# Row scatters beside a matrix inverse: two lanes, each waiting for the landing of its predecessor

## The chip, the core and the metric

The kernel runs on one core of a Trainium2 chip. The core has five engines with queues of their own: TensorE (PE; its weight loads are shown as PEld), VectorE (DVE), ScalarE (ACT), GpSimd (POOL) and SyncE (SP, which here only issues transfers), and 16 DMA engines that all queues share. The metric is the device time of one execution in microseconds (us).

## The reference, cut to what matters

Two transformer layers follow each other. The first (causal attention over 2 x 2048 tokens of 256 channels, then a small expert network) is not touched. The second has a Nyström attention, for which 32 matrices of 64 x 64 (2 sequences x 16 heads) are inverted by an iteration, and a mixture of 16 experts, of which each token uses 4:

```python
def iterative_inv(mat, n_iter=6):
    ...
    for _ in range(n_iter):
        KV = jnp.matmul(K, V)
        V = jnp.matmul(0.25 * V, 13 * I - jnp.matmul(KV, 15 * I - jnp.matmul(KV, 7 * I - KV)))
    return V
...
tidx, tw = _route(x, router_weight, e_bias)          # 4 experts and 4 weights of every token
g = jnp.einsum('th,eih->tei', x, gate_w)
u = jnp.einsum('th,eih->tei', x, up_w)
h = jax.nn.silu(g) * u
yo = jnp.einsum('tei,ehi->teh', h, down_w)
routed = jnp.einsum('te,teh->th', combine, yo)       # combine: tw at tidx, else 0
```

The kernel does not multiply every token by every expert. It copies the row of each token four times into a table in DRAM (`slots`), sorted by expert, and each expert then reads its own tiles of 128 rows.

## The kernel before

The second layer runs as a row of blocks, one after the other: `join_and_project`, `landmarks`, `kernel3`, `inverse`, `kernel1`, `experts`. At the end of a block all engines meet: each closes its own queue (records named COMPARE_BRANCH, where it still waits for a semaphore, and DRAIN), POOL waits for all the others and then lets all engines into the next block.

`inverse` has two jobs. The first is the iteration: TensorE multiplies (L1764), ScalarE and VectorE take the products back out (L1789, L1862), and a last product with the values (L1778) is copied to `W` (L1792). VectorE has, ahead of its part of the iteration and between its first steps, the counting that finds out at which row of `slots` each copy of a token belongs (`place`, ended by the semaphore `place_ok`).

The second job is POOL's. There are N = 4096 tokens, which lie as 32 tiles of 128 rows in `xrows`, 256 numbers and 16 more for a tag each, 272 x 4 B = 1088 B a row. One scatter (L1648, an indirect DMA issued on POOL's own queue) sends one tile of 128 rows to the places in `slots`. Four copies of 32 tiles make 128 scatters; the first `EARLY = 64` of them are issued in `inverse`, in two rounds k = 0, 1 of 32, and the other 64 in `kernel1` (a few ahead of each step's normalisation). Each round begins with an iota (L1731) that writes the tags of that copy into `xrows`; the second round's iota therefore waits until all scatters of the first have read it, by the semaphore `sent`, to which every scatter adds 16 when it has landed. At the end of the block POOL waits until `sent` has all 64.

```python
                if k:
                    pool.wait_ge(sent, 16 * k * NR)
                ...
                for t in range(min(NR, early - k * NR)):
                    if k == 0 and t % (NR // 2) == 0:
                        pool.wait_ge(rows_in[t // (NR // 2)], 16)
                    scatter(nc, slots_dram, place[:, k, t:t + 1], xrows[:, t, :]).then_inc(sent, 16)
            pool.wait_ge(sent, 16 * early)
```

The order on each engine is that of the code; nothing is scheduled by a planner. In `kernel1` POOL's first steps build an identity and a mask (`k_hm`), from which VectorE makes `k_kbd` (L2042), which TensorE's first product there (L1981) needs; SP loads the experts' weights from the block's start.

Of the kernel before, what the change touches and what calls it, by code (L numbers as in the profile page):

```python
# [80 lines left out]
def wait(eng, sem, value):  # L81

    if not (isinstance(value, int) and value <= 0):
        eng.wait_ge(sem, value)
# [1562 lines left out]
def scatter(nc, dst, index, src):  # L1647
    return nc.gpsimd.indirect_dma_start(out=dst, out_offset=bass.IndirectOffsetOnAxis(ap=index.bitcast(U32), axis=0), in_=src,  # L1648
                                        in_offset=None)


def inverse(nc, KTb, Vb, VTb, tbd, W, comb, rank, picked, place, share, owner, rows_dram, xrows, slots_dram, early, TOPK, NPR, ITERS,
# [7 lines left out]
    sem = lambda name: nc.alloc_semaphore(name=name)  # L1660
# [6 lines left out]
    NR, E = comb.shape[1], comb.shape[2]  # L1667
# [13 lines left out]
    placef = sb("r_placef", [P, TOPK, NR])  # L1681
    before = sb("r_before", [1, NT, E])
    ownerf = sb("r_ownerf", [1, NT])
    consts, counted, taken, place_ok, tag_ok, sent = (sem(f"r_{n}") for n in ("consts", "counted", "taken", "place_ok", "tag_ok", "sent"))
    chain_p = sem("r_chain_p")
    pm = ps("i_pm", [P, 2 * NG, 4 * P])
    pq = pm[:, :, 0:4 * M].rearrange("p b (k m) -> p b k m", m=M)
# [4 lines left out]
    with nc.Block() as block:  # L1692

        @block.sync
        def _(sp):
            for i in range(2):
                half = slice(i * NR // 2, (i + 1) * NR // 2)
                sp.dma_start(xrows[:, half, 0:C], rows_dram.rearrange("(n p) c -> p n c", p=P)[:, half]).then_inc(rows_in[i], 16)

        @block.gpsimd  # L1700
        def _(pool):
            nc.gpsimd.memset(eye[:], 0.0).then_inc(id0, 1)
            for h in range(2):
                pool.wait_ge(id0, h + 1)
                nc.gpsimd.affine_select(out=eye[:], in_=eye[:], compare_op=ALU.not_equal, fill=1.0, base=-h * M,
                                        pattern=[[-1, M]], channel_multiplier=1).then_inc(id0, 1)
            pool.wait_ge(id0, 3)
            for i, v in enumerate((7.0, 15.0, 13.0)):
                nc.gpsimd.tensor_scalar(eyes[:, i, :], eye[:], v, None, ALU.mult).then_inc(eye_ok, 1)
            step = Steps(pool, chain_p)  # L1710

            step(nc.gpsimd.memset(below[:], 1.0))
            step(nc.gpsimd.affine_select(out=below[:], in_=below[:], compare_op=ALU.is_gt, fill=0.0, base=0,
                                         pattern=[[1, P]], channel_multiplier=-1))
            step(nc.gpsimd.memset(ones[:], 1.0))
            step(nc.gpsimd.memset(one_e[:], 1.0))
            step(nc.gpsimd.memset(keep[:], 1.0))
            step(nc.gpsimd.memset(keep[:, :, 0:1], 0.0))
            step(nc.gpsimd.iota(fours[:], pattern=[[P, NR]], base=0, channel_multiplier=0))
            step(nc.gpsimd.iota(tiles_i[:], pattern=[[1, NT]], base=0, channel_multiplier=0))  # L1720
            step(nc.gpsimd.tensor_copy(steps_[:], fours[:]))
            nc.gpsimd.tensor_copy(tiles_f[:], tiles_i[:]).then_inc(consts, 1)

            nc.gpsimd.memset(xrows[:, :, C:], 0.0).then_inc(tag_ok, 1)
            pool.wait_ge(place_ok, 1)
            pool.wait_ge(tag_ok, 1)
            for k in range(-(-early // NR)):

                if k:
                    pool.wait_ge(sent, 16 * k * NR)  # L1730
                nc.gpsimd.iota(xrows[:].bitcast(I32)[:, :, C:C + 1], pattern=[[P * TOPK, NR], [1, 1]], base=k,  # L1731
                               channel_multiplier=TOPK).then_inc(tag_ok, 1)
                pool.wait_ge(tag_ok, k + 2)
                for t in range(min(NR, early - k * NR)):
                    if k == 0 and t % (NR // 2) == 0:
                        pool.wait_ge(rows_in[t // (NR // 2)], 16)
                    scatter(nc, slots_dram, place[:, k, t:t + 1], xrows[:, t, :]).then_inc(sent, 16)
            pool.wait_ge(sent, 16 * early)

        @block.tensor  # L1740
        def _(pe):
# [623 lines left out]
def two_layers(nc, x, Wq, bq, Wk, bk, Wv, bv, gamma, beta, Wr, br, W1, b1, W2, b2, w_qkv, w_proj, router_wT, e_bias,  # L2365
# [41 lines left out]
    with nc.cleanup_on_exit():  # L2407
        with ExitStack() as layer:
# [4 lines left out]
            with ExitStack() as lm:  # L2413
# [6 lines left out]
                with ExitStack() as k23:  # L2420
                    s2 = lambda name, shape: k23.enter_context(nc.sbuf_tensor(name, shape, F32))
                    comb = s2("comb", [P, N // P, E])
                    rank = s2("r_rank", [P, 2, N // P, E])
                    picked = k23.enter_context(nc.sbuf_tensor("r_picked", [P, N // P, E], BF16))
                    tbd = s2("tbd", [P, NPR, 32])
                    k2T, inv, invT = (s2(n, [P, NPR, P]) for n in ("k2T", "inv", "invT"))
                    stacked = [a[:].rearrange("p n c -> p (n c)")[:, 0:NPR * M].rearrange("p (n m) -> p n m", m=M) for a in (k2T, inv, invT)]
                    with ExitStack() as kv:
                        s3 = lambda name, shape: kv.enter_context(nc.sbuf_tensor(name, shape, F32))
                        V1 = s3("V1", [P, B, NPR // B, T // P, 32])  # L2430
                        QL, KL = (s3(n, [P, B * C // P, M]) for n in ("QL", "KL"))
                        qbd = s3("qbd", [P, NPR, P])
                        with ExitStack() as c:
                            join_and_project(nc, flat(x), xn, att, ffn, gamma, beta, x1, rows_dram, turned, w_qkv, router_wT, QT, KT, V1,
                                             QL, KL, comb, (k2T, inv, invT, qbd), B, T, C, M, c)
                        with ExitStack() as c:
                            k2 = c.enter_context(nc.sbuf_tensor("k2", [P, NPR, P], F32))
                            landmarks(nc, QL, KL, qbd, KS, k2, *stacked, T, M, DA, NPR, c)
                        with ExitStack() as c:
                            kernel3(nc, qbd, KT, V1[:].rearrange("p b q t e -> p (b q) t e"), tbd, e_bias, comb, rank, picked, GROUPS,  # L2440
                                    TOP_GROUPS, TOP_K, SCALE, T, M, NPR, c)
                    with ExitStack() as c:
                        inverse(nc, *stacked, tbd, W, comb, rank, picked, place, share, owner, rows_dram, xrows, slots, EARLY, TOP_K, NPR, ITERS, c)
# [43 lines left out]
```

## Time and profile before

| what | value |
|---|---|
| median of three timed runs | 2433.9 us (2431.24 to 2438.53) |
| the profiled execution's own time | 2437.13 us |
| its span, first to last instruction | 2435.1 us |
| `inverse`, from POOL's first memset to the next block's first step | 1793.0 to 1908.4 us |
| POOL's scatters in it, first to last start | 1816.3 to 1900.3 us |
| `kernel1` | 1908.4 to 2066.5 us |
| `experts` | 2066.5 us to the end |

The profile gives times from the span's start. On the timeline a row is a start, a duration, engine, line, operation, and in brackets how long the engine was idle before it and what ended that. For a scatter the duration is the time in which POOL writes the descriptors of the transfer; the transfer lands after that. The view of one line also lists what an engine's sequencer did at it (a `q` behind the engine's name), among it the DRAIN of a block's end. The view of one tile gives the time from a DMA's issue to its landing.

### The profile page before, as it was taken

The numbers are of one execution on the slowest core, as the hardware profiler recorded it, in microseconds if no ns is written. First come the engines' busy times: TensorE is split into PE (matmuls) and PEld (weight loads), VectorE is DVE, ScalarE is ACT, GpSimd is POOL, SyncE is SP. The second block draws the span as 40 slices with busy tenths as digits, with TensorE's granted clock in tenths as the row PEclk, the third lists the DMA queues.
The fourth block names the chain that finished last, engine by engine and source line by source line (L and its number), as shares of the span: only waits on it lengthen the run. The fifth ranks groups of instructions, "written<-read, shape, count | busy, mean of one in ns | idle before, by whom it ended". The sixth has DMA issues, their size and how long they took to land. (4 is left out here: it accounts for less than half of the span.)

```text
span 2435.1 us, 36664 instructions
## 1 busy us (share of the span) xinstructions
PE 1925.7 (79%) x12991; PEld 1022.9 (42%) x12991; DVE 1624.5 (67%) x3949; ACT 967.6 (40%) x1831; POOL 487.1 (20%) x555
## 2 busy tenths in 40 slices
PE   0009996989999999999999915876868687999976
PEld 0006662133333333333333203554548465888843
DVE  8974446978778787878786059836745597344455
ACT  1103331056665666666666811224533254323200
POOL 1220002100000000000000023101127687566600
PEclk9999996589999999999999967889989899999998
DMA  2126656730202020111200055300022533455575
GB/s 84 35 75 219 219 181 203 254 92 1 80 1 79 6 74 23 58 42 39 59 22 10 1 173 185 118 35 1 1 86 106 202 129 117 156 168 170 173 268 182
DMA packets 170580, 251.29 MB, mean 103 GB/s; under 512 B 18946, under 2 KB 140674, under 8 KB 168738
## 3 DMA queue, kind: packets, MB, share of 16 engines
q1 hardware_dynamic: 137666, 171.20, 22.2%
q0 software_dynamic: 20064, 65.16, 7.2%
q10 hardware_dynamic: 12672, 12.58, 1.5%
q8 instruction: 108, 1.77, 0.3%
q14 instruction: 70, 0.57, 0.1%
HBM read 124.49 MB, written 124.01 MB: 102 GB/s over the span
## 5 line engine op out<-in xcount | busy, mean ns | idle before, releaser
L942 ACT ACTIVATE c_prob<-c_pst 128x512 f32<-128x512 f32 (+1 forms) x1152 | 585.6, 578 | 431.6 <-PE c_pst L897 225.2
L971 DVE TENSOR_REDUCE c_mx<-c_pf 128x1 f32<-128x512 f32 x768 | 498.8, 684 | 45.0 <-PE c_pf L872 43.2
L872 PE MATMUL c_pf<-c_ka,c_qa 97*128 97x512 bf16 (+3 forms) x1280 | 444.0, 375 | 59.3 <-DVE c_mx L971 25.2
L897 PE MATMUL c_pst<-c_qa,c_ka 100*128 100x512 bf16 (+3 forms) x1280 | 418.6, 352 | 15.2 <-ACT c_prob L942 5.4
L913 PE MATMUL c_po<-c_prob,c_vh 128*32 128x512 f32 (+3 forms) x2560 | 290.1, 539 | 0.0
L968 DVE CUSTOM_DVE_ANT_0 c_spare<-c_pf,c_cut 128x128 f32<-128x128 f32 (+3 forms) x512 | 240.9, 483 | 66.6 <-PE c_pf L872 66.0
L872 PEld LDWEIGHTS c_pf<-c_ka,c_qa 97*128 97x128 bf16 x1280 | 124.2, 98 | 304.6 <-DVE c_mx L971 166.2
L897 PEld LDWEIGHTS c_pst<-c_qa,c_ka 100*128 100x128 bf16 x1280 | 123.4, 98 | 286.5 <-ACT c_prob L942 209.2
L857 POOL DMA_DIRECT2D s_att<-c_att x8 | 4.3, 537 | 929.0 <-DVE c_att L1005 929.0
L1648 POOL DMA_INDIRECT s_parts<-x_yr,x_tags x144 | 139.4, 968 | 87.4 <-DVE x_yr L2326 64.6
L2214 PE MATMUL x_ps<-x_gu,x_xs 128*128 x576 | 137.7, 382 | 0.0
L1648 POOL DMA_INDIRECT s_slots<-x_rows,place x128 | 127.5, 996 | 35.4 <-issue 27.6
L262 PE MATMUL ln_pk<-ln_ident,ln_st 128*32 128x128 f32 x1 | 0.4, 372 | 167.0 <-DVE ln_st L322 167.0
L2312 DVE TENSOR_TENSOR x_h<-x_ps,x_sg 128x256 f32<-128x256 f32 x72 | 30.5, 424 | 144.4 <-ACT x_sg L2283 144.4
L2214 PEld LDWEIGHTS x_ps<-x_gu,x_xs 128*128 128x128 f32 x576 | 105.0, 192 | 11.6
L901 PE MATMUL c_pst<-c_negk,c_idb 128*128 128x128 bf16 x512 | 99.0, 222 | 0.0
L993 DVE COPY c_osb<-c_po 128x512 f32<-128x512 f32 x32 | 21.9, 685 | 102.2 <-PE c_po L913 102.2
L913 PEld LDWEIGHTS c_po<-c_prob,c_vh 128*32 128x32 f32 x2560 | 54.9, 108 | 74.9 <-issue 48.9
L2250 PE MATMUL x_ps<-x_xT,x_gu 128*128 128x512 f32 x128 | 64.0, 649 | 22.3 <-DMA x_xT<-s_turned 22.2
L1171 PE MATMUL d_pT<-d_ident,qbd 128*128 128x128 f32 x64 | 12.5, 359 | 86.0 <-DVE qbd L1240 86.0
L2276 ACT COPY x_xs<-x_ps 128x512 f32<-128x512 f32 x72 | 42.2, 585 | 86.2 <-PE x_ps L2203 86.1
L1473 PE MATMUL t_p<-x_rows,t_qst 128*128 128x512 f32 x128 | 62.2, 631 | 17.1 <-POOL t_qst L1456 8.2
(341 smaller groups left out, 3029.1 us busy)
## 6 DMA issues: line engine op xcount, KB each, us to landing
s_slots<-c_zero POOLq DMA_DIRECT2D x6, 3264.0 KB, 12.6
x_xr<-s_slots SPq DMA_DIRECT2D x72, 272.0 KB, 2.7
x_rows<-s_parts SPq DMA_DIRECT2D x8, 2048.0 KB, 8.6
c_qa<-s_qs SPq DMA_DIRECT2D x32, 384.0 KB
c_ka<-s_ks SPq DMA_DIRECT2D x32, 384.0 KB
s_vs<-b_va SPq DMA_DIRECT2D x32, 256.0 KB, 3.5
c_vh<-s_vs SPq DMA_DIRECT2D x8, 1024.0 KB, 13.5
s_qs<-b_parts SPq DMA_DIRECT2D x16, 384.0 KB, 3.0
```

Source lines behind the costliest of these rows:

```text
L872: nc.tensor.matmul(pf[:, i % NF, 0:kn], qa[0:R0, s, hh, qt * P:(qt + 1) * P], ka[0:R0, s, hh, k0:k0 + kn], start=True, stop=True).then_inc ...
L897: mm = nc.tensor.matmul(pst[:, u % NS, at:at + qn], ka[0:R1, s, hh, kt * P:(kt + 1) * P], qa[0:R1, s, hh, qb * QB + q0:qb * QB + q0 + qn], ...
L901: mm = nc.tensor.matmul(pst[:, u % NS, at:at + P], idb[:], negk[:], start=False, stop=True)
L913: mm = nc.tensor.matmul(po[HV * h:HV * h + HV, q0:q0 + qn], vh[:, s, kt, h, :], prob[:, a % NP, h, at:at + qn], start=(kt == 0), stop=(a i ...
L942: nc.scalar.activation(prob[:, g % NP, hh, 0:w], pst[:, u % NS, 0:w], ACT.Exp).then_inc(exp_ok, 1)
L968: nc.vector.tensor_tensor_reduce(spare[:, j % 2, 0:kn], pf[:, a % NF, 0:kn], cut[:, W1 - kn:], 1.0, 0.0, ALU.add, ALU.max, mx[:, fh, qt, p ...
L971: nc.vector.tensor_reduce(mx[:, fh, qt, part:part + 1], pf[:, a % NF, 0:kn], AX.X, ALU.max).then_inc(max_ok, 1)
L1473: mm = nc.tensor.matmul(p3[:, i * HT // 2:(i + 1) * HT // 2], qst[:, r % 2], KT[:, bass.ds(bm, 1), i * HT // 2:(i + 1) * HT // 2][:, 0], s ...
L1648: return nc.gpsimd.indirect_dma_start(out=dst, out_offset=bass.IndirectOffsetOnAxis(ap=index.bitcast(U32), axis=0), in_=src, in_offset=None)
L2214: mm = nc.tensor.matmul(pgu[:, m % 2, i, :], xs[:, m % 2, i, k, :], gu[:, k, bass.ds(e, 1), :].rearrange("p o n -> p (o n)"), start=(k == ...
L2250: mm = nc.tensor.matmul(pg[:, q % 2, i, :], gu[:, k, E + e, i * I:(i + 1) * I], xT[:, c % 2, k, :], start=(k == 0), stop=(k == K - 1))
L2276: nc.scalar.copy(xs[:, n % 2], pT[:, n % 2]).then_inc(xs_ok, 1)
```

## The change

The one semaphore `sent` becomes two. Scatter n (counted over both rounds) adds to `sent[n % 2]` and, ahead of its issue, waits until the scatters of its lane that came before it have all landed. The iota of the second round and the block's end wait for both.

```diff
-    consts, counted, taken, place_ok, tag_ok, sent = (sem(f"r_{n}") for n in ("consts", "counted", "taken", "place_ok", "tag_ok", "sent"))
+    consts, counted, taken, place_ok, tag_ok = (sem(f"r_{n}") for n in ("consts", "counted", "taken", "place_ok", "tag_ok"))
+    sent = [sem(f"r_sent{i}") for i in range(2)]
...
                 if k:
-                    pool.wait_ge(sent, 16 * k * NR)
+                    for i in range(2):
+                        pool.wait_ge(sent[i], 16 * k * NR // 2)
...
-                    scatter(nc, slots_dram, place[:, k, t:t + 1], xrows[:, t, :]).then_inc(sent, 16)
-            pool.wait_ge(sent, 16 * early)
+                    n = k * NR + t
+
+                    wait(pool, sent[n % 2], 16 * (n // 2))
+                    scatter(nc, slots_dram, place[:, k, t:t + 1], xrows[:, t, :]).then_inc(sent[n % 2], 16)
+            for i in range(2):
+                pool.wait_ge(sent[i], 16 * early // 2)
```

`wait` leaves out a wait for zero, so the first scatter of each lane has none. No instruction that computes or issues is added, removed or moved on any engine. On POOL, at the start of the scatters, there stands before (`r_rows_in0` and `r_rows_in1` tell that the two halves of `xrows` are loaded, `r_tag_ok` that the tags are written):

```order
L1724 MEMSET x_rows 128x32x16
L1731 IOTA x_rows 128x32 [waits r_tag_ok,c_filled]
L1648 DMA s_slots<-x_rows,place 18432x272 [waits r_rows_in0,r_tag_ok]
L1648 DMA s_slots<-x_rows,place 18432x272 x15
L1648 DMA s_slots<-x_rows,place 18432x272 [waits r_rows_in1]
```

and in the changed kernel:

```order
L1725 MEMSET x_rows 128x32x16
L1733 IOTA x_rows 128x32 [waits r_tag_ok,c_filled]
L1648 DMA s_slots<-x_rows,place 18432x272 [waits r_rows_in0,r_tag_ok]
L1648 DMA s_slots<-x_rows,place 18432x272
L1648 DMA s_slots<-x_rows,place 18432x272 [waits r_sent0]
L1648 DMA s_slots<-x_rows,place 18432x272 [waits r_sent1]
```

A run of 15 scatters that waited for nothing has become scatters that wait in turn for one of the two semaphores; from the third on every scatter has such a wait. At the end of the block, still on POOL, there stands before:

```order
L1648 DMA s_slots<-x_rows,place 18432x272 [waits r_tag_ok]
L1648 DMA s_slots<-x_rows,place 18432x272 x31
L1692 UNCONDITIONAL_BRANCH [waits r_sent]
L1938 UNCONDITIONAL_BRANCH [waits barrier_Pool_Activation_PE_DVE_SP_gather]
L41 MEMSET k_ident 128x128
```

and in the changed kernel:

```order
L1648 DMA s_slots<-x_rows,place 18432x272 [waits r_sent0]
L1648 DMA s_slots<-x_rows,place 18432x272 [waits r_sent1]
L1693 UNCONDITIONAL_BRANCH [waits r_sent1,r_sent0]
L1944 UNCONDITIONAL_BRANCH [waits barrier_Pool_Activation_PE_DVE_SP_gather]
L41 MEMSET k_ident 128x128
```

The block's end waits for two semaphores in place of one, and behind it the order is the same.

## Rows read from the trace of the kernel before

**Rows 1.** The page: span.

```profile
span 2435.1 us, 36664 instructions
```

**Rows 2.** Chain that ended last, its earliest piece: start us, us, what.

```profile
2066.48 2.59 DMA x_xr<-s_slots
```

**Rows 3.** Stretches: length; busy (count) of PE, PEld, DVE, ACT, POOL; PEclk, DMA share, GB/s.

```profile
1816.00:1902.00 86.00, 74.70 (x2240) 73.16 (x2240) 40.07 (x83) 26.65 (x69) 64.30 (x65) 0.91 0.29 106
1905.00:1908.00 3.00, 0.00 (x0) 0.00 (x0) 0.00 (x0) 0.00 (x0) 0.00 (x0) 0.50 0.00 0
1912.00:1920.00 8.00, 6.56 (x28) 4.35 (x30) 5.75 (x6) 1.78 (x2) 6.18 (x7) 0.50 0.96 298
```

**Rows 4.** Line L1692, the end of `inverse`: duration ns min/median/max, first and last start.

```profile
L1692 PEldq DRAIN  x1: 787/787/787, 1900.6 to 1900.6; - x1
L1692 ACTq DRAIN  x1: 14/14/14, 1902.2 to 1902.2; - x1
L1692 POOLq COMPARE_BRANCH  x1: 38/38/38, 1902.8 to 1902.8; - x1
L1692 POOLq DRAIN  x1: 5290/5290/5290, 1902.9 to 1902.9; - x1
```

**Rows 5.** Timeline of all engines at the end of `inverse`.

```profile
1901.38 0.58 ACT L1792 COPY W<-i_pm 128x512 f32<-128x512 f32 x1 [2.16 <-PE i_pm L1778]
...
1908.45 0.20 POOL L41 MEMSET k_ident<- 128x128 f32 x1 [7.19 <-POOLq L1692]
...
1909.70 2.50 DVE L2042 TENSOR_TENSOR k_kbd<-KS,k_hm 128x512 f32<-128x512 f32 x4 [14.16 <-POOL k_hm L1945]
...
1912.25 1.65 PE L1981 MATMUL k_p<-k_kbd,QT 64*128 64x256 f32 x6 [10.91 <-DVE k_kbd L2042]
```

**Rows 6.** Timeline of POOL, the scatters of `inverse`.

```profile
1815.47 0.26 POOL L1731 IOTA x_rows<- 128x32 int32 x1 [16.66 <-DVEq L1845]
1816.27 1.10 POOL L1648 DMA_INDIRECT s_slots<-x_rows,place  x1 [0.54 <-POOL x_rows L1731]
...
1837.13 3.00 POOL L1648 DMA_INDIRECT s_slots<-x_rows,place  x1 [0.30 <-issue]
...
1858.12 0.96 POOL L1648 DMA_INDIRECT s_slots<-x_rows,place  x1 [0.30 <-issue]
1860.61 0.25 POOL L1731 IOTA x_rows<- 128x32 int32 x1 [1.53 <-DMA s_slots<-x_rows,place]
1861.13 0.99 POOL L1648 DMA_INDIRECT s_slots<-x_rows,place  x1 [0.28 <-POOL x_rows L1731]
...
1900.30 0.96 POOL L1648 DMA_INDIRECT s_slots<-x_rows,place  x1 [0.30 <-issue]
```

**Rows 7.** Tile s_slots from 1985 to 2056 us, in `kernel1`: issue to landing.

```profile
DMA to landing us min/median/max: 2.4/2.5/3.6
```

**Rows 8.** Timeline of all engines in `experts`: a scatter released by VectorE.

```profile
2256.05 0.69 DVE L2326 COPY x_yr<-x_ps 128x512 f32<-128x512 f32 x1
...
2257.01 0.97 POOL L1648 DMA_INDIRECT s_parts<-x_yr,x_tags  x1 [0.81 <-DVE x_yr L2326]
```

**Rows 9.** Line L1918, the end of `kernel1`: columns as in rows 4.

```profile
L1918 POOLq DRAIN  x1: 7265/7265/7265, 2055.8 to 2055.8; - x1
```

**Rows 10.** Timeline of POOL at the end of `kernel1`.

```profile
2046.54 1.01 POOL L1648 DMA_INDIRECT s_slots<-x_rows,place  x1 [0.17 <-issue]
2047.85 0.96 POOL L1648 DMA_INDIRECT s_slots<-x_rows,place  x1 [0.30 <-PE k_pt L1992]
...
2053.99 3.76 POOL L1964 TENSOR_TENSOR k_en<-k_e,k_rs 128x1024 f32<-128x1024 f32 x2 [1.39 <-DVE k_rs L2059]
```

**Rows 11.** Line L787, the end of the first layer's attention: columns as in rows 4.

```profile
L787 POOLq DRAIN  x1: 797/797/797, 1416.5 to 1416.5; - x1
```

## The prediction, made before the changed kernel ran

> **What bounds the kernel now.** I began with the page: the span is 2435.1 us [rows 1], and the profiled execution took 2437.13 us, so 2.0 us lie around the span. The chain that ended last begins, as the view gives it, at 2066.48 us [rows 2], which is after `inverse`, so it does not say what ends that block. For this I read the block's end, line L1692. Of the engines that work there, TensorE closes its queue at 1900.6 us, and ScalarE, whose copy to `W` is the last step of the iteration, at 1902.2 [rows 4, 5]. POOL still waits for the last landing until 1902.8, and then its DRAIN takes 5.29 us [rows 4]. The next block starts at 1908.45, released by POOL alone [rows 5]. So the iteration is not what ends the block; POOL's chain is: 64 scatters, the last landing, the DRAIN. It ends some 6 us after the others have closed their queues (1908.2, the DRAIN's end, against 1902.2), and every microsecond that it grows moves the start of `kernel1`: POOL's mask, VectorE's `k_kbd` behind it and TensorE's first product behind that stand in a row [rows 5], and SP's loads wait at the same barrier.
>
> How tight the scatters lie: the second round's first starts at 1861.13 us and its last, 31 later, at 1900.30 [rows 6], a pitch of 39.17 / 31 = 1.264 us: 0.96 us of writing descriptors and 0.30 us between two. A pair of them takes 2.527 us. When one lands is seen at the two places where POOL waits for it: the last scatter of the first round starts at 1858.12 and the iota that waits for its landing at 1860.61, 2.49 us later; the last of all starts at 1900.30 and the wait for it ends at about 1902.8, 2.5 us later [rows 4, 6]. In `kernel1` the same scatters land after 2.4 us at least, 2.5 in the middle and 3.6 at most [rows 7]. So a scatter lands 2.4 to 2.5 us after its start, and less than two pitches: already before the change two are in flight, hardly ever three. The bound that the change names is nearly met by the engine's own pace, and its price hangs on tenths of a microsecond.
>
> **The change part by part.** The order of instructions stays the same; what is new is a wait ahead of 62 of the 64 scatters. Behind a waiting scatter on POOL's queue there are only the next scatters, the second round's iota and the block's end. Nobody in `inverse` waits for POOL meanwhile; the block's end does.
>
> A scatter that waits starts at the landing of its lane's predecessor plus a release. The trace has two rows of a scatter that carries a wait and was held up by it: behind the iota of the second round it starts 0.28 us after the iota's end [rows 6], and in `experts` VectorE ends at 2256.05 + 0.69 = 2256.74 and the scatter starts at 2257.01, 0.27 us later, though POOL had been idle for 0.81 us [rows 8]. I take 0.28. For the landing I take 2.45 us, between the least of 2.4 and the 2.49 at the iota, in which that one's own release is still contained. A lane then takes 2.45 + 0.28 = 2.73 us from scatter to scatter, against the 2.527 us that the pair takes now. POOL is still busy with the other lane's scatter for 0.96 us and free again 0.2 us ahead of the release, so the lane and not the pitch decides. A round of 32 has 15 such steps in each lane, two rounds 30: 30 x (2.73 - 2.527) = 30 x 0.203 = 6.1 us.
>
> From both sides: with a landing of 2.40 it is 30 x 0.153 = 4.6 us; with 2.49 and a release of 0.30, the gap between scatters that wait for nothing, 30 x 0.263 = 7.9 us. Now and then a landing is late; a few like the 3.6 of rows 7, 1.1 us each, would add up to 2 us more, since a lane has no slack to take them in. The scatter that took 3.00 us [rows 6] holds up everything behind it today as well and costs nothing new. Two semaphores in place of one at the iota and at the end cost a record of POOL's sequencer each, like the 0.04 us one at the block's end [rows 4]: nothing that counts.
>
> What a landing costs can also be had from the Trainium skill (DMA: Bandwidth & Descriptors, "Anatomy of one DMA — SWDGE (gpsimd) path"): a transfer from POOL's queue has about 2.0 us of fixed time, most of it the receipt of the last write, and beyond that its bytes at 436 GB/s. For 128 x 1088 B this is an estimate of 2.32 us, and the sum by it would be 30 x (2.32 + 0.28 - 2.527) = 2.2 us; the rows have 2.4 to 2.5, and go before it. The rule speaks against the change as such: who waits for each landing pays that receipt each time.
>
> The DRAIN of 5.29 us stays. It is not a wait for landings, since the last was in at 1902.8 [rows 4]. In `kernel1`, where the last two scatters start at 2046.54 and 2047.85, POOL's last work ends at 2053.99 + 3.76 = 2057.75 and the DRAIN at 2055.8 + 7.27 = 2063.1 [rows 9, 10], again 5.3 us after it, though scatters went out there two at a time with other work between. So the spacing of the scatters does not set it.
>
> After the block everything moves as one piece: `kernel1` and `experts` begin at barriers, and their transfers are issued behind these. TensorE's granted clock is no term: in the idle stretch it is at 0.50, the lower of its two levels (1.2 GHz), from 1905 on, and still so when the work of `kernel1` has begun [rows 3]; a pause that is 6 us longer begins and ends at the same level.
>
> So the sum: 2437.13 + 6.1 = 2443.2 us for an execution like the profiled one. That one lies 3.2 us above the median of the runs, 2433.9; on the median's scale the forecast is **2440.0 us**, 0.25% more.
>
> **The rivals.** *A: the wait never binds.* If a scatter is made ready while it waits, it could start right at the landing, as the iota did: 2.49 us after the start of its predecessor, release included, is less than 2.527. Then the change does nothing, since it asks for what is so already: 2434 us, 2435 with a few late landings. Against it are the two rows with 0.28 us, the one in `experts` above all, where there was time to make ready. That an instruction is decoded and put into a queue ahead of its semaphores, and goes to the processors only when these are there, is what the Trainium skill says (Perfetto Trace Analysis, "DMA Instruction — SWDGE (GPSIMD)"); by that A would be expected, unless the 0.28 us lie behind that queue, as the rows have it.
>
> *B: the release costs more.* The very first scatter starts 0.54 us after the iota's end (1816.27 - 1815.73) [rows 6]; it waits for two semaphores. Were this the price of a wait for a landing too, the sum would be 30 x (2.45 + 0.54 - 2.527) = 13.9 us: 2447.8 us, clearly slower. It decides from a release of 2.527 + 7.3 / 30 - 2.45 = 0.32 us on. Against it: in all but three places the changed scatters have one wait each, and where POOL had been idle in `experts` the release took 0.27.
>
> *C: the DRAIN shrinks.* Where POOL had issued few transfers it was 0.80 us [rows 11]. With that, 6.1 - 4.5 = 1.6 us remain: 2435.5 us. Against it is the end of `kernel1`. Even with A, 2437.13 - 4.5 would be only 4.5 us, 0.2%, to the good.
>
> **How the numbers follow.** A measurement of this kernel can tell about 0.3%, 7.3 us, from no change. The forecast's own case has 0.61: 0.45 for 4.6 to 7.3 us, and 0.16 for more, by the upper bound and late landings. A has 0.14, B 0.14, C 0.07, and 0.04 are left for a gain of over 7.3 us that I can't name, as nothing in the block's end is long enough. Slower by over 0.3%: 0.16 + 0.14 = 0.30; within: 0.45 + 0.14 + 0.07 = 0.66; faster: 0.04. For the range I go from A, 2434 less 2 us for the spread of runs, to the forecast's upper bound with late landings, 2433.9 + 7.9 + 2 = 2444, and on towards B, to 2447.
>
> **What would show it.** Between two scatters of POOL the idle time should be 0.30 and about 0.50 us in turn, or 0.40 each, the second named as ended by a DMA to `s_slots`; the pitch should be 1.36 us; the last scatter should start 6 us after 1900.30, and the DRAIN behind it still be 5.3 us; the stretch from there to the end should be as long as before. An unchanged pitch of 1.264 would speak for A, one over 1.39 for B, a DRAIN under 4 us for C. If the scatters are later and the end is not, the barrier was not the path.

## The result, and the profile after

| | before | after |
|---|---|---|
| median (six runs each, side by side) | 2434.31 us (2431.24 to 2438.53) | 2461.42 us (2460.28 to 2464.66) |
| ratio, 95% interval | | 1.0114 [1.0101, 1.0127] |
| the profiled execution | 2437.13 us | 2458.07 us |

The change makes the kernel 27 us slower, 1.1%. The forecast was 2440.0 us with a range up to 2447: the sign was right, the size was missed by a factor of more than four.

The end of `inverse` (line L1693 of the changed kernel, columns as in rows 4) first:

```profile
L1693 PEldq DRAIN  x1: 787/787/787, 1901.2 to 1901.2; - x1
L1693 ACTq DRAIN  x1: 14/14/14, 1902.7 to 1902.7; - x1
L1693 POOLq COMPARE_BRANCH  x1: 38/38/38, 1926.3 to 1926.3; - x1
L1693 POOLq DRAIN  x1: 5295/5295/5295, 1926.4 to 1926.4; - x1
```

Beside [rows 4], TensorE and ScalarE close their queues 0.5 to 0.6 us later than before. POOL does so 23.5 us later, with the same DRAIN of 5.3 us behind it. The timeline of all engines at that place answers to [rows 5]:

```profile
1901.94 0.59 ACT L1798 COPY W<-i_pm 128x512 f32<-128x512 f32 x1 [2.15 <-PE i_pm L1784]
...
1931.98 0.20 POOL L41 MEMSET k_ident<- 128x128 f32 x1 [7.25 <-POOLq L1693]
...
1933.24 2.50 DVE L2048 TENSOR_TENSOR k_kbd<-KS,k_hm 128x512 f32<-128x512 f32 x4 [37.28 <-POOL k_hm L1951]
...
1935.79 1.65 PE L1987 MATMUL k_p<-k_kbd,QT 64*128 64x256 f32 x6 [33.89 <-DVE k_kbd L2048]
```

VectorE's idle time ahead of `k_kbd` grew from 14.16 to 37.28 us and TensorE's from 10.91 to 33.89: nothing absorbs the wait. `kernel1` then lasts as long as before; the chain that ended last begins at its end, as in [rows 2], and the page gives the span:

```profile
span 2456.0 us, 36668 instructions
```

```profile
2090.80 2.79 DMA x_xr<-s_slots
```

The account of the two profiled executions, after against before: up to the first scatter -0.75 us (1815.52 against 1816.27), from there to the start of `kernel1` 116.46 against 92.18, **+24.3**, `kernel1` 158.8 against 158.0, +0.8, and from there to the end 365.2 against 368.6, -3.4. Together 20.9. The medians differ by 27.1. The last piece changes from one execution to the next: it was 362.3 us in the run without waits (2427.1 - 2064.78) and 368.3 in the one with one lane (2539.3 - 2170.94), both below. What has to be explained is the 24.3.

The groups of POOL's instructions by line show it in one row each. The kernel before, from 1785 to 1909 us (line engine op tile, count, busy us and mean ns, idle us just before them and what ended it):

```profile
L1648 POOL DMA_INDIRECT s_slots<-x_rows,place x64 | 64.1, 1001 | 19.7 <-issue 18.9 <-POOL x_rows L1731 0.8
```

and the changed kernel, from 1785 to 1932 us:

```profile
L1648 POOL DMA_INDIRECT s_slots<-x_rows,place x64 | 64.0, 1001 | 43.6 <-DMA s_slots<-x_rows,place 37.1 <-issue 5.5 <-POOL x_rows L1733 1.0
```

The scatters themselves cost what they did; 43.6 - 19.7 = 23.9 us of idle time are new, nearly all of it ended by a landing. How it is spread shows on POOL's timeline, which answers to [rows 6]:

```profile
1815.52 1.11 POOL L1648 DMA_INDIRECT s_slots<-x_rows,place  x1 [0.54 <-POOL x_rows L1733]
...
1856.20 0.96 POOL L1648 DMA_INDIRECT s_slots<-x_rows,place  x1 [0.30 <-issue]
1859.61 0.96 POOL L1648 DMA_INDIRECT s_slots<-x_rows,place  x1 [2.45 <-DMA s_slots<-x_rows,place]
1860.87 0.96 POOL L1648 DMA_INDIRECT s_slots<-x_rows,place  x1 [0.30 <-issue]
1863.88 0.96 POOL L1648 DMA_INDIRECT s_slots<-x_rows,place  x1 [2.05 <-DMA s_slots<-x_rows,place]
1865.14 0.96 POOL L1648 DMA_INDIRECT s_slots<-x_rows,place  x1 [0.30 <-issue]
1867.97 0.96 POOL L1648 DMA_INDIRECT s_slots<-x_rows,place  x1 [1.86 <-DMA s_slots<-x_rows,place]
...
1903.64 0.96 POOL L1648 DMA_INDIRECT s_slots<-x_rows,place  x1 [0.46 <-DMA s_slots<-x_rows,place]
1904.91 0.96 POOL L1648 DMA_INDIRECT s_slots<-x_rows,place  x1 [0.32 <-DMA s_slots<-x_rows,place]
1906.33 0.96 POOL L1648 DMA_INDIRECT s_slots<-x_rows,place  x1 [0.46 <-DMA s_slots<-x_rows,place]
...
1923.77 0.96 POOL L1648 DMA_INDIRECT s_slots<-x_rows,place  x1 [0.32 <-DMA s_slots<-x_rows,place]
```

There are two regimes. From 1903.64 on 15 steps take 20.13 us, a pitch of 1.342, with 0.46 and 0.31 us of idle time in turn: what the prediction described. Ahead of that, while the iteration runs, POOL stands still time and again for longer: for 0.75 to 1.36 us up to 1849 us, and for up to 2.45 us after that. Carried over all 62 waits, the calm regime would have cost 62 x (1.342 - 1.264) = 4.8 us. The long waits are the other 19 us or so.

What differs between the regimes shows in the DMA view (queue, kind: packets, MB, share of 16 engines' time). The changed kernel from 1843 to 1903 us:

```profile
q0 software_dynamic: 1488, 4.32, 19.7%
q8 instruction: 13, 0.21, 1.4%
```

and from 1903 to 1926 us, where it has no row for q8:

```profile
q0 software_dynamic: 816, 2.37, 27.7%
```

Queue q0 is the scatters', 48 packets each. Queue q8 brings instructions, in packets of 0.21 MB / 13 = 16 KB, and in this block it is active only while TensorE works through the iteration's thousands of small products. This gave the theory that I tested, **F** (for fetches): a scatter is spread over 16 DMA engines and has landed when the last of them is done; a 16 KB packet of instructions on one of these holds up that engine's share. The kernel before has such packets too, but its scatters wait for nobody.

### The profile page after: what moved, and what is told of

Read it like the earlier page. It is cut to its first block and busy times, and to the rows that moved or that the text cites. A ratio compares the mean times of both kernels' runs of the same rounds, so it can differ in the third digit from the quotient of the medians.

```text
span 2456.0 us, 36668 instructions
## 1 busy us (share of the span) xinstructions
PE 1925.2 (78%) x12991; PEld 1024.3 (42%) x12991; DVE 1624.4 (66%) x3949; ACT 968.3 (39%) x1831; POOL 487.9 (20%) x555
## 5 line engine op out<-in xcount | busy, mean ns | idle before, releaser
L1648 POOL DMA_INDIRECT s_slots<-x_rows,place x128 | 127.7, 998 | 59.3 <-DMA s_slots<-x_rows,place 37.1
```

## The experiments

The rivals of F were: **W**, each added wait costs by itself; **C**, the work of the engines on the iteration (not the fetching of instructions) slows the transfers; and later **P**, the two scatters in flight delay each other, and **S**, two semaphores cost something. These letters are those of the expectations; C, and B under "Places earlier", are not the prediction's rivals of the same letter.

**Four lanes, and three.** In the changed kernel (the waits at the iota and at the block's end follow the number of lanes, and are left out here):

```diff
-    sent = [sem(f"r_sent{i}") for i in range(2)]
+    LN = 4                    # 3 in the other run
+    sent = [sem(f"r_sent{i}") for i in range(LN)]
...
-                    wait(pool, sent[n % 2], 16 * (n // 2))
-                    scatter(nc, slots_dram, place[:, k, t:t + 1], xrows[:, t, :]).then_inc(sent[n % 2], 16)
+                    wait(pool, sent[n % LN], 16 * (n // LN))
+                    scatter(nc, slots_dram, place[:, k, t:t + 1], xrows[:, t, :]).then_inc(sent[n % LN], 16)
```

> Four lanes in place of two: every scatter from the fifth on still carries a wait, for the landing of the scatter four before it. Theory F (TensorE's instructions are fetched by DMA in packets of 16 KB, one of the 16 DMA engines is held up by each, and a scatter whose share on that engine comes then lands up to 2 us late; two lanes can't hide that): the latest landings seen with two lanes, about 4.4 us, and a release of 0.3 are less than four pitches of 1.264, 5.06 us, so no wait binds: 84 us from the first scatter's start to the last one's as in the kernel before, and a time within 0.3% of it, 2434 to 2437 us. Theory W (each wait costs some 0.38 us of its own, landed or not): 60 waits remain, 107 us and about 2458 us. Theory C (the landings are late because the engines that compute load the memories): as F here.

> Three lanes. F and C: three pitches are 3.79 us; an ordinary landing of 2.43 is hidden whole, a late one of 4.0 to 4.4 misses by 0.5 to 0.9. With 17 instruction packets beside the scatters, each making one or two landings late, some 5 us (4 to 9) more than the kernel before: 89 us from first to last scatter, 2438 to 2443 us. W: 107 us, 2458 us.

Four lanes: 2434.01 us, ratio to before 0.9996 [0.9983, 1.0009]. Three lanes: 2441.5 us (seven runs, 2435.8 to 2443.8), ratio 1.0020 [1.0002, 1.0037], inside what F expected. With four lanes there are 60 waits, two fewer than in the change, and their price is nothing, so W falls. POOL's group of the scatters, four lanes and then three (this stretch holds two scatters of `kernel1` as well):

```profile
L1648 POOL DMA_INDIRECT s_slots<-x_rows,place x64 | 64.2, 1003 | 19.9 <-issue 18.6 <-POOL x_rows L1734 1.0 <-DMA s_slots<-x_rows,place 0.3
```

```profile
L1648 POOL DMA_INDIRECT s_slots<-x_rows,place x66 | 67.5, 1022 | 23.0 <-issue 16.8 <-DMA s_slots<-x_rows,place 5.0 <-POOL x_rows L1734 1.0
```

A lane of four gives a landing 4 x 1.264 = 5.1 us, less the release, and the idle time that a landing ended comes to 0.3 us; a lane of three gives 3.8, and it comes to 5.0; with two it is 2.5, and it comes to 37.1 (the usual 0.30 us ahead of each of these scatters is part of these sums). A landing can be late in the run of four lanes too, as its round's end shows, where POOL must wait for all of them:

```profile
1861.46 0.96 POOL L1648 DMA_INDIRECT s_slots<-x_rows,place  x1 [0.30 <-issue]
1866.02 0.25 POOL L1734 IOTA x_rows<- 128x32 int32 x1 [3.60 <-DMA s_slots<-x_rows,place]
```

4.56 us from the last scatter to the iota, where the kernel before had 2.49 [rows 6]. The DMA view of this stretch, from 1861.4 to 1866 us, has one packet on q8; in the kernel before, from 1858 to 1861 us, it has none.

**No waits.** The changed kernel with both semaphores and without the one line that waits:

```diff
-                    wait(pool, sent[n % 2], 16 * (n // 2))
```

> The changed kernel with its two semaphores, each counting every other scatter, and without the wait ahead of each scatter (the waits at the round's end and at the block's end stay, now two each). Theory F: the waits alone bring the time, so this is the kernel before: 2434 us, within 0.3%. Theory S (two semaphores, or two waits at the ends, cost by themselves): a part of the 27 us stays, 2438 us or more.

2433.96 us, ratio 0.9993 [0.9978, 1.0009]: S falls, and the whole loss lies in the waits.

**Two iterations, and then a stream of empty products.** The changed kernel with 2 of the 6 iterations (it leaves out the other four), and the same with 1500 products of one element behind them, which nobody reads:

```diff
-M, ITERS = 64, 6
+M, ITERS = 64, 2
```

```diff
             pe.wait_ge(dv_ok, ITERS * 3 * NG)
+            for _ in range(1500):
+                nc.tensor.matmul(pm[0:1, 1, 0:1], below[:, 0:1], ones[:, 0:1], start=True, stop=True)
```

> The changed kernel (two lanes) with two of the six iterations of the inverse; the other four are left out. TensorE, ScalarE and VectorE have then nothing to do for most of the scatters' stretch, and TensorE's instructions of four iterations are not fetched. F and C: late landings end when the iteration ends; from then on a pair takes 2.69 us, and first to last scatter is 84 + 5.5 + a few = 90 to 95 us in place of 108. W: 106 to 108 us as in the changed kernel.

> As the run with two iterations, and behind these 1500 products of one by one on TensorE, which nobody reads and for which ScalarE and VectorE do nothing: instructions to be fetched, hardly any data. F: some 12 packets of instructions (3000 instructions, 256 a packet) lie beside the scatters again, landings of 3 to 4.4 us come back there, and first to last scatter is 8 us or more longer than with two iterations alone. C: no longer than with two iterations alone, within 1 us. W: 106 to 108 us in both.

One profiled execution each. With two iterations 2435.09 us, and the scatters take 92.2 us from the first start to the last (108.25 in the change, 84.03 before). With the stream 2449.23 us and 102.1. The DMA view from 1850 to 1892 us, two iterations and then the stream:

```profile
q0 software_dynamic: 1440, 4.18, 26.8%
...
s_slots<-x_rows,place POOLq DMA_INDIRECT x30
```

```profile
q0 software_dynamic: 1094, 3.17, 20.9%
q8 instruction: 12, 0.20, 2.0%
...
s_slots<-x_rows,place POOLq DMA_INDIRECT x23
```

In the same 42 us 30 scatters went out without fetches, and 23 beside 12 of them. VectorE and ScalarE are busy there for 0.1 us at most, and each product reads 128 x 1 numbers twice and writes one, so the work on the iteration is not what delays the landings, and C falls. A stream that does next to nothing brings back 9.9 us, 0.83 for each of the 12 packets. That the fetching does it, and not that TensorE is active at all, rests on the order of the packets in the next run. TensorE's products and its weight loads, one ahead of each product, show the blocks:

```profile
1867.30 6.81 PE L1783 MATMUL i_pm<-r_ones,r_below 128*1 128x1 bf16 x256 [0.41 <-issue]
1874.51 6.81 PE L1783 MATMUL i_pm<-r_ones,r_below 128*1 128x1 bf16 x256 [0.40 <-issue]
```

```profile
1867.29 3.24 PEld L1783 LDWEIGHTS i_pm<-r_ones,r_below 128*1 128x1 bf16 x128 [0.51 <-issue]
1870.76 3.24 PEld L1783 LDWEIGHTS i_pm<-r_ones,r_below 128*1 128x1 bf16 x128 [0.23 <-issue]
1874.51 3.23 PEld L1783 LDWEIGHTS i_pm<-r_ones,r_below 128*1 128x1 bf16 x128 [0.51 <-issue]
```

The DMA view from 1867.3 to 1881.7 us, in which the two rows of products fall:

```profile
q8 instruction: 4, 0.07, 2.0%
```

512 products with 512 weight loads are 1024 instructions, and 4 packets came beside them: 256 instructions a packet. After every 128 loads, which with their products are 256 instructions, the loads pause for 0.23 to 0.51 us. That an engine's instructions are refilled in blocks of 16 KiB, 256 of them, over a DMA queue that the sequencer drives is in the Trainium skill (Runtime: NRT & Kernel Launch, "Instruction fetch mechanics"). The trace agrees: 16 KB a packet, 256 instructions a packet. The same section calls the cost of crossing a block's end "mostly hidden"; for TensorE it is a pause of 0.23 to 0.51 us in its loads here, for a transfer that somebody waits for it is more (1.45 us in the mean, next run).

**One lane.** The disputed cost by itself: every scatter waits for the one before (with one semaphore, at the iota and at the block's end too).

```diff
-                    wait(pool, sent[n % 2], 16 * (n // 2))
+                    wait(pool, sent[0], 16 * n)
```

> The changed kernel with one lane instead of two: each scatter waits for the landing of the one before it, so that the idle time of GpSimd ahead of every scatter shows one landing. Theory F (TensorE's instruction fetches delay a landing here and there): while TensorE works, until about 1901 us, most pitches are 2.7 us (2.43 landing and 0.28 to release) and some 12 to 17 are longer by 0.5 to 2 us; after it all are 2.7. 64 scatters in 64 x 2.7 = 173 us and some 10 to 15 for the late ones, 183 to 190 in all against 84 before, so 2434 + 100 to 106 = 2534 to 2540 us. Theory P (two scatters in flight delay each other, and the long idles come from that): with one in flight every pitch is near 2.7 in both stretches, 173 us, 2523 us.

2541.33 us (one execution), 1.3 us above the range of F and 18 above P. POOL's idle time ahead of a scatter now shows each landing:

```profile
1841.69 0.96 POOL L1648 DMA_INDIRECT s_slots<-x_rows,place  x1 [1.74 <-DMA s_slots<-x_rows,place]
1844.38 0.96 POOL L1648 DMA_INDIRECT s_slots<-x_rows,place  x1 [1.73 <-DMA s_slots<-x_rows,place]
1849.22 0.96 POOL L1648 DMA_INDIRECT s_slots<-x_rows,place  x1 [3.89 <-DMA s_slots<-x_rows,place]
1851.91 0.96 POOL L1648 DMA_INDIRECT s_slots<-x_rows,place  x1 [1.73 <-DMA s_slots<-x_rows,place]
```

The step is 2.69 us, or it is 3.2 to 4.8. What happens in the long one from 1844.38 us shows in three DMA views, from 1845.8 to 1846.5 us, from there to 1847.65, and from there to 1848.5:

```profile
q0 software_dynamic: 45, 0.13, 49.6%
```

```profile
q8 instruction: 1, 0.02, 5.0%
```

```profile
q0 software_dynamic: 3, 0.01, 5.6%
```

In the undisturbed step before it all 48 packets of the scatter fall between 1843.1 and 1843.8 us. Here 45 do the like on time, and three, as many as one of 16 engines has of 48, come only behind the packet of instructions. The trace's packet times have this order again and again: in 12 of the 14 long steps exactly three packets of the scatter start after the instruction packet has ended. The 3 of the 17 packets that lie beside short steps ran while no packet of a scatter was under way. This is F, and C can't give it, as it gives no reason why one sixteenth of a scatter alone should be late.

The DMA view of the two regimes, from 1814 to 1902 us and then from 1902 to 2005 (the last column is the median time to landing in us):

```profile
q8 instruction: 17, 0.28, 1.4%
...
s_slots<-x_rows,place POOLq DMA_INDIRECT x25, 3.3
```

```profile
q0 software_dynamic: 1824, 5.29, 13.8%
...
s_slots<-x_rows,place POOLq DMA_INDIRECT x38, 2.4
```

Of the 25 steps in the first stretch 14 are long; of the 38 in the second none is. So P falls: with a single scatter in flight the landings are as late. The stretch of 190.55 us is 62 x 2.69 + 3.2 (the one with the iota) = 170.0, and 20.5 us more. Nearly all of it lies in the 14 long steps, 1.45 us each in the mean. A packet's own time is 0.014 x 16 x 88 / 17 = 1.16 us. That only the full count of 16 means landed, since the engines finish independently, and that a DMA engine takes a whole packet from one queue before it turns to another, is what the Trainium skill says (DMA: Bandwidth & Descriptors, "Why a DMA increments its semaphore by 16 and not by 1" and "Queues, rings and completion order"). By it, as an estimate, a scatter whose share stands behind one such packet lands up to 1.16 us late. The order of the packets agrees; the size does not, as the long steps are 1.45 us late in the mean and the one shown 2.15. There the packet itself took 0.92 us (5.0% of 16 engines' time in 1.15 us). The three packets behind it took 0.76 us together, where three take 0.37 in the undisturbed step, and they had not started when it began, though the other 45 were through. Why they had not stays open.

**Places earlier.** If POOL's chain sets the block's end, it can also be made to start sooner. In the kernel before, VectorE works out the places of all four copies before POOL may start; the block needs two of them.

```diff
             nc.gpsimd.memset(xrows[:, :, C:], 0.0).then_inc(tag_ok, 1)
-            pool.wait_ge(place_ok, 1)
...
                 pool.wait_ge(tag_ok, k + 2)
+                pool.wait_ge(place_ok, k + 1)
...
-                for k in range(TOPK):
+                for k in range(early // NR):
                     of_choice(placef[:, k], ahead[:].rearrange("p e t -> p t e"), k)
-                both(nc.vector.tensor_copy, place[:], placef[:])
-                lanes.join(0)
-                dve.sem_inc(place_ok, 1)
+                    both(nc.vector.tensor_copy, place[:, k], placef[:, k])
+                    lanes.join(0)
+                    dve.sem_inc(place_ok, 1)
...
+                    elif it == 2 and j == 0:
+                        find_late_places()          # the other two copies
```

> The kernel before, with another edit: VectorE hands GpSimd the places of the first copy as soon as they are there, those of the second after it, and works out those of the other two copies, which only the next block needs, in the third iteration. Theory B (the end of this block is set by GpSimd's chain, first place to last landing, then 5.3 us): the first scatter starts 3 x 1.93 = 5.8 us earlier, the last one too, and the block ends where the iteration allows: ScalarE is done 5.7 us before the block's end at present, so 4 to 5.5 us are gained, 2434 - 4 to 5.5 = 2429 to 2430 us. Theory I (the iteration sets the end as soon as the scatters move, or scatters under VectorE's work for the places are slowed by it): 0 to 2 us gained, 2432 to 2434 us.

2431.92 us against 2435.0 beside it, ratio 0.9983 [0.997, 0.9995]: faster, but between the two expectations. The group of the scatters, and three rows of POOL's timeline:

```profile
L1648 POOL DMA_INDIRECT s_slots<-x_rows,place x64 | 66.7, 1041 | 30.6 <-issue 18.9 <-DVEq L1845 11.3 <-POOL x_rows L1730 0.4
```

```profile
1810.64 1.32 POOL L1648 DMA_INDIRECT s_slots<-x_rows,place  x1 [11.29 <-DVEq L1845]
...
1858.45 0.25 POOL L1730 IOTA x_rows<- 128x32 int32 x1 [2.47 <-DMA s_slots<-x_rows,place]
...
1898.39 0.96 POOL L1648 DMA_INDIRECT s_slots<-x_rows,place  x1 [0.30 <-issue]
```

The first scatter starts 5.6 us earlier than in [rows 6], the last only 1.9. Of the 3.7 us given back, 66.7 - 64.1 = 2.6 are scatters that were slower themselves, and 2.47 - 1.53 = 0.9 is a late landing at the round's end, beside a packet on q8 (the DMA view from 1855 to 1858 us has one): the effect of F at one of the two places where this kernel waits. `kernel1` starts at 1906.53 instead of 1908.45. This is the only kernel here that beats the one before, by about 0.2%.

## Why the prediction was wrong

**Right: what bounds the block.** POOL's chain ends `inverse`, and what it grows by goes through to the end: +24.3 us there, and nothing of it comes back in `kernel1`. The DRAIN stays at 5.3 us, so rival C fell.

**Right: the price of a wait, when the landing is on time.** Landing and release were taken as 2.45 + 0.28 = 2.73 us; the one lane shows 2.69, the two lanes a pair of 2 x 1.342 = 2.68. The 6.1 us of the sum would have been 30 x (2.684 - 2.527) = 4.7. The lane and not the pitch decides, as forecast (POOL is free 0.5 us ahead of the release; the prediction's 0.2 is its lead on the landing). The waits bind, so A fell; B's release of 0.54 us did not appear, and its 2447.8 us was still too little.

**Wrong: the term for late landings.** "Now and then a landing is late; a few like the 3.6 of rows 7, 1.1 us each, would add up to 2 us more." That term was 24.2 - 4.7 - 0.4 (the iota's wait, 1.88 against 1.53) = 19 us. The size of one was about right, 19 / 17 = 1.1 us for each packet of instructions that fell beside the scatters (in the one lane, 14 of 17 hit and cost 1.45 us each); their number was not, as "a few" were some 17. Nor are they exceptions: they have a cause that runs through the whole iteration. A landing of 4.56 us, as in the run of four lanes, spans more than three pitches of 1.264 us, so "hardly ever three" in flight does not hold either. I took the landing from two waits, at the round's end and the block's end, and from a median in another block, and called the maximum there an exception. The kernel before waits for landings in only two places, and in that execution neither was late; two other executions had 4.56 us (four lanes) and a wait of 2.47 (places earlier) at the same iota. The count that the prediction needed stood in the DMA view of the kernel before, from 1780 to 1920 us, where one row counts the disturbances:

```profile
q8 instruction: 20, 0.33, 1.0%
```

A share of 1.0% of 16 engines looks like nothing. It is 20 packets of 0.010 x 16 x 140 / 20 = 1.1 us each in the mean; one of them holds up three of a scatter's 48 packets, and the scatter has landed only when all 48 are through.

**The range** ended at 2447, and the late landings were allowed 2 us in it. Had each of 17 of these packets been priced at the 1.1 us of the row that I quoted, the forecast would have been 2440 + 19 = 2459 us.

## What to carry to other kernels

A wait for each landing turns the spread of the landings into time, where an engine that only queues transfers pays for the last one alone; price such a wait by the distribution and not by a median or by a few boundary waits. How many lanes are enough goes by the late landings too: here four, which give a landing 5.1 us, made the waits free; three, with 3.8 us, cost 0.2%; two, whose 2.53 us falls 0.16 short even of an undisturbed landing and its release, 1.1%. TensorE, with thousands of short instructions, was itself a DMA customer here: count the rows of the instruction queue wherever somebody waits for a transfer.

## What the hardware showed that I had not expected

- TensorE's instruction packets (16 KB per 256 instructions, 1.16 us each in the mean) make the scatters beside them land 3.3 us after their issue in the middle instead of 2.4 (one lane), though they are only 1.4% of the DMA engines' time.
- In the stream of empty products, where a weight load and its product take 27 ns together (6.81 us / 256), TensorE's loads pause for 0.23 to 0.51 us after every 256 instructions. The pause is not a wait for the next packet, which starts only some 1.1 us after it: the DMA view has none on q8 from 1865.8 to 1868.3 us, and the pause ends at 1867.29. What it is stays open.
- Undisturbed, a scatter that waits for the one before is steady to 0.03 us (1.72 to 1.75 us of idle time in the one lane, but for the step with the iota); the spread lies in the steps beside packets of instructions.
